# Last layer with weights in the rows, summed on VectorE; parts of the routing and shared work moved between phases

## The diff under test

In the last layer:

- Each row scattered into `slot_x` carries, beside the tags and row numbers, the four weights of its token (WIDE grows from D + 2K to D + 3K). A quad picks its own weight with its own row number, and ScalarE multiplies the results by it while it copies them out of PSUM, one copy for each of two groups of 128 slots instead of one for both. The combination then is three plain additions for a batch, all on VectorE.
- Batch 6's eight scatters are issued at the start of the last phase instead of at the end of attention, and the wait for all scatters at the end of attention is gone. The buffers they need are kept across the phases.
- The columns of batch 0 for the last layer (normalised, transposed, split in halves) are made in attention's last head rounds.
- Batch 7's routing is spread differently over rounds 0 and 1. Within a round the second half of the down projection and the addition to x come one round later. Behind the quads, rounds 5, 6 and 7 each hold the combination of two batches, and two are left after them.

In the first layer the last two routing rounds (6 and 7) come without their shared units; these follow behind the ranks and the table. Small steps of the scale computation lose copies and drains.

Columns and router:

```diff
 DMA = 16
 
...
@@ -223,11 +223,9 @@
 
     def pool_scale(self, pool, b):
         pool.wait_ge(self.var_ready, at(b + 1))
-        pool.tensor_tensor(self.scale_shift[:, 0, :], self.variance[:, :], self.W["half"][:, :], ALU.pow)
-        pool.drain()
-        pool.tensor_tensor(self.scale_shift[:, 1, :], self.minus_mean[:, :], self.scale_shift[:, 0, :], ALU.mult)
-        pool.drain()
-        pool.tensor_copy(self.norm[:, b, :, :], self.scale_shift[:, :, :]).then_inc(self.scale_ready, 1)
+        pool.tensor_tensor(self.norm[:, b, 0, :], self.variance[:, :], self.W["half"][:, :], ALU.pow).then_inc(self.power, 1)
+        pool.wait_ge(self.power, at(b + 1))
+        pool.tensor_tensor(self.norm[:, b, 1, :], self.minus_mean[:, :], self.norm[:, b, 0, :], ALU.mult).then_inc(self.scale_ready, 1)
 
     def act_normalise(self, act, b, n):
 
...
@@ -412,11 +410,11 @@
             dve.tensor_tensor(self.scatter_at[n][:, :], self.slot[:, :], self.lost[:, :], ALU.add).then_inc(self.slots_ready, 1)
             dve.scalar_tensor_tensor(out=self.columns.xn[n][:, :, D:D + K], in0=self.slot[:, :].rearrange("p (j k) -> p j k", k=K),
                                      scalar=float(self.tag), in1=self.lost[:, :].rearrange("p (j k) -> p j k", k=K),
-                                     op0=ALU.add, op1=ALU.add).then_inc(self.tags_ready, 1)
+                                     op0=ALU.add, op1=ALU.add)
             dve.tensor_tensor(self.weight_raw[:, :, :], self.expo[:, :, :], self.expo_rec[:, :].unsqueeze(2).to_broadcast([P, J, K]), ALU.mult)
             dve.drain()
-            dve.tensor_tensor(self.W["weight"][:, b, :], self.weight_raw[:, :, :].rearrange("p j k -> p (j k)"),
-                              self.kept[:, :], ALU.mult)
+            dve.tensor_tensor(self.columns.xn[n][:, :, D + 2 * K:WIDE], self.weight_raw[:, :, :],
+                              self.kept[:, :].rearrange("p (j k) -> p j k", k=K), ALU.mult).then_inc(self.tags_ready, 1)
 
     def pool_dispatch(self, pool, b, n):
 
...
 
-        self.gu_psum, self.y_psum, self.tanh_ready, self.hidden_ready, self.x_added = m.sems(
-            "shared_gu_psum shared_y_psum shared_tanh_ready shared_hidden_ready shared_x_added")
+        self.gu_psum, self.down_psum, self.tanh_ready, self.hidden_ready, self.x_added = m.sems(
+            "shared_gu_psum shared_down_psum shared_tanh_ready shared_hidden_ready shared_x_added")
...
@@ -488,12 +486,11 @@
 
                 mm = pe.matmul(self.ps_y[:, j, :], self.hidden[:, q, j * P:(j + 1) * P], self.W["shared_down"][:, q, :],
                                start=(q == 0 and j == 0), stop=(q == HC - 1), skip_group_check=True)
-        if half == 1:
-            mm.then_inc(self.y_psum, 1)
+        mm.then_inc(self.down_psum, 1)
 
     def dve_add(self, dve, b):
 
-        dve.wait_ge(self.y_psum, at(b + 1))
+        dve.wait_ge(self.down_psum, at(2 * b + 2))
         dve.scalar_tensor_tensor(out=self.W["x"][:, b, :, :], in0=self.ps_y[:, :, :], scalar=0.25,
                                  in1=self.W["x"][:, b, :, :], op0=ALU.mult, op1=ALU.add).then_inc(self.x_added, 1)
 
```

Experts, and the first layer:

```diff
@@ -709,7 +706,11 @@
             if not isinstance(i, int) or self.RING * i + n >= self.SLOTS:
 
                 act.wait_ge(self.routed_dma[n % self.SLOTS], DMA * self.PAIRS * (self.slot_uses(i, n) - 1))
-            act.activation(self.slot_out[n % self.SLOTS][:, :, :], self.ps_y[n % 2][:, :, :], ACT.Copy).then_inc(self.out_ready, 1)
+            act.wait_ge(self.row_ready, self.at(q + 1))
+            for r in range(self.PAIRS):
+                op = act.activation(self.slot_out[n % self.SLOTS][:, r, :], self.ps_y[n % 2][:, r, :], ACT.Copy,
+                                    scale=self.row[n % self.SLOTS][:, r, 1:2])
+            op.then_inc(self.out_ready, 1)
 
         def step(i, n):
             if self.exists(i, n + 1):
...
@@ -764,14 +765,15 @@
             dve.tensor_tensor(self.mine[:, :, :], self.slot_in[r][:, :, D:D + K],
                               W["own_slot"][:, q, :].unsqueeze(2).to_broadcast([P, self.PAIRS, K]), ALU.is_equal)
             dve.drain()
-            dve.tensor_tensor(self.my_rows[:, :, :], self.mine[:, :, :], self.slot_in[r][:, :, D + K:WIDE], ALU.mult)
-            dve.drain()
-            dve.tensor_reduce(self.row[:, :], self.my_rows[:, :, :], AX.X, ALU.add)
+            dve.tensor_tensor(self.my_rows[:, :, :, :], self.mine[:, :, :].unsqueeze(2).to_broadcast([P, self.PAIRS, 2, K]),
+                              self.slot_in[r][:, :, D + K:WIDE].rearrange("p r (v k) -> p r v k", k=K), ALU.mult)
             dve.drain()
             if not isinstance(i, int) or self.RING * i + n >= self.SLOTS:
 
                 dve.wait_ge(self.routed_dma[r], DMA * self.PAIRS * (self.slot_uses(i, n) - 1))
-            dve.tensor_scalar(self.row_at[r][:, :], self.row[:, :], float(NOWHERE), None, ALU.add).then_inc(self.row_ready, 1)
+            dve.tensor_reduce(self.row[r][:, :, :], self.my_rows[:, :, :, :], AX.X, ALU.add)
+            dve.drain()
+            dve.tensor_scalar(self.row_at[r][:, :], self.row[r][:, :, 0], float(NOWHERE), None, ALU.add).then_inc(self.row_ready, 1)
 
         def step(i, n):
...
@@ -804,6 +806,7 @@
     QE, PAIRS, QUADS, SLOTBUFS = 4, 2, E // 4, 4
     RING = 4
     UNITS = 2 * NB
+    DENSE = NB - 2
...
@@ -1167,19 +1167,24 @@
                         to_logits_t(b + 1)
                     if b + 2 < NB:
                         transposes(b + 2)
-                    gate_up(b, 0)
+                    if b < DENSE:
+                        gate_up(b, 0)
                     if b + 1 < NB:
                         to_logits(b + 1)
-                    else:
-                        ranks(b)
-                    gate_up(b, 1)
-                    if b + 1 < NB:
-                        ranks(b)
+                    if b < DENSE:
+                        gate_up(b, 1)
+                    ranks(b)
                     if b > 0:
                         table(b - 1)
+                    if 0 < b <= DENSE:
                         down(b - 1)
+                gate_up(DENSE, 0)
+                gate_up(DENSE, 1)
                 table(NB - 1)
-                down(NB - 1)
+                gate_up(DENSE + 1, 0)
+                gate_up(DENSE + 1, 1)
+                down(DENSE)
+                down(DENSE + 1)
 
                 slot_columns(0)
...
                     tag(b)
-                    unit_tanh(b)
+                    if b < DENSE:
+                        unit_tanh(b)
                     if b == 0:
                         act.wait_ge(W["x_rest_in"], DMA)
                     if b + 3 < NB:
                         normalise(b + 3)
 
+                unit_tanh(DENSE)
+                unit_tanh(DENSE + 1)
...
@@ -1503,9 +1513,12 @@
                     if b % 2 and b > 2:
                         add_shared((b - 3) // 2)
                     place(b)
-                    unit_hidden(b)
+                    if b < DENSE:
+                        unit_hidden(b)
+                unit_hidden(DENSE)
                 tokens()
                 below()
+                unit_hidden(DENSE + 1)
                 add_shared(3)
                 slot_hidden(0)
                 weigh()
...
@@ -1544,8 +1557,8 @@
 
 
     EARLY = 4
-    POOLS = (1, 2, 5)
-    ORDER = (0, 1, 3, 2, 4, 6, 5, 7)
+    AFTER = {4: (), 5: (0, 1), 6: (2, 3), 7: (4, 5)}
+    SUMMED = 6
```

Last layer and attention:

```diff
-        columns1 = Columns(m_route, W, W["norm1"], [m_route.sb(f"xn{n}", [P, J, WIDE]) for n in range(2)],
+        xt = [W["xt0"], [m.sb(f"xt1{part}", [P, C, S], F32R) for part in ("hi", "lo")]]
+        columns = Columns(m, W, W["norm1"], xn, xt, ps_xt[:, :], norm_made=True, made=1)
+        columns1 = Columns(m_route, W, W["norm1"], W["route_xn"],
                            [[m_route.sb(f"xt_{part}", [P, C, S], F32R) for part in ("hi", "lo")]], ps_t[:, :])
         router = Router(m_route, W, columns1, 1, 2, ps_route[:, 0:S], logits_bank, rank_bank)
         shared = Shared(m, W, columns, ps_gu, ps_y)
@@ -1571,8 +1584,9 @@
         size = J * K * D
         gathered = [experts.weights[:, :, :].rearrange("p n w -> p (n w)")[:, b * size:(b + 1) * size].rearrange(
             "p (jk d) -> p jk d", d=D) for b in range(NB)]
-        weight = m.sb("weight", [P, J * K])
-        combined, combined_pool, out_dma = m.sems("combined combined_pool out_dma")
+        sums = m.sb("sums", [P, J, 2, D])
+        total = m.sb("total", [P, J, D])
...
@@ -1596,80 +1610,68 @@
                     sp.dma_start(gathered[b][:, :, :].rearrange("p (j k) d -> p j (k d)", k=K),
                                  W["routed"].rearrange("(b j p k) d -> b p j (k d)", p=P, j=J, k=K)[b]
                                  ).then_inc(gather_dma[b], DMA)
-                for b in ORDER:
-
-                    if b in POOLS:
-                        sp.wait_ge(combined_pool, POOLS.index(b) + 1)
-                    else:
```

(145 more changed lines are left out.)

53 lines of the change are left out of this document (17 added, 36 removed).

## The program it belongs to

```python
def layernorm(x): return (x - mean(x)) / sqrt(var(x) + 1e-5)

def ffn(x):                                   # called twice, on layernorm(x), with the same weights
    flat = x.reshape(N, 256)                  # N = 8 * 256 tokens
    scores = softmax(flat @ Wr + router_bias) # 64 experts
    topk_scores, topk_idx = top_k(scores, 4)
    w = topk_scores / topk_scores.sum(-1)
    pos = running count of tokens per expert, in the order of (token, k)
    valid = pos < 64                          # an expert takes 64 rows, later ones are dropped
    xb[expert, pos] = flat[token]
    h = silu(xb @ Wg) * (xb @ Wu)             # per expert, 256 -> 64
    yb = h @ Wd                               # 64 -> 256
    out[token] += yb[expert, pos] * w * valid
    hs = silu(flat @ Sg) * (flat @ Su)        # two shared experts of width 256, together 512
    return out + sum over the shared experts of hs @ Sd

x = x + 0.5 * ffn(layernorm(x))
x = x + attention(layernorm(x))               # 16 heads of 128, 4 key/value heads, 256 tokens a batch
x = x + 0.5 * ffn(layernorm(x))
```

## Where the time went without the edit

| what | value |
|---|---|
| time, median of 3 runs | 867.83 us (864.71 to 868.79) |
| the profiled execution | 866.08 us, its span 864.2 us |
| busy share: PE, DVE, ACT, POOL | 91%, 71%, 60%, 43% |
| attention | until about 702 us |
| last layer | from about 704 us |
| its quads on TensorE | 754.6 to 803.1 us |

### Profiler output for the unedited kernel

How to read it: one execution, slowest core, us unless ns; L and a number is a source line. 1 busy time by engine, 2 the same in 40 slices (tenths; PEclk the granted TensorE clock), 3 DMA queues, 4 the chain that set the end, 5 groups by cost and what they waited for, 6 DMA issues and landing times. The chain is left out here.

```text
span 864.2 us, 19687 instructions
## 1 busy us (share of the span) xinstructions
PE 783.8 (91%) x6713; PEld 735.4 (85%) x6713; DVE 611.1 (71%) x1603; ACT 519.0 (60%) x1394; POOL 374.1 (43%) x511
## 2 busy tenths in 40 slices
PE   2996999968999999999999999999999949999955
PEld 2896788957899999999999999999999948888855
DVE  5675344646777888888988888888887834555598
ACT  3552444316777877877878878878878732244210
POOL 3677750337530364454444543643022040346382
PEclk9999899989999999999999999999999979999978
DMA  9570697534910001101100100100000039845561
GB/s 291 206 268 14 214 342 238 172 105 161 360 64 1 26 26 51 36 16 45 44 8 30 51 2 22 50 5 13 1 7 5 2 104 310 233 126 163 210 265 49
DMA packets 86340, 93.67 MB, mean 108 GB/s; under 512 B 6840, under 2 KB 78778, under 8 KB 86050
## 3 DMA queue, kind: packets, MB, share of 16 engines
q1 hardware_dynamic: 76832, 72.17, 26.1%
q0 software_dynamic: 9216, 20.11, 7.2%
q10 hardware_dynamic: 194, 0.14, 0.1%
HBM read 63.78 MB, written 38.14 MB: 118 GB/s over the span
## 5 line engine op out<-in xcount | busy, mean ns | idle before, releaser
L427 POOL DMA_INDIRECT slot_x<-route_xn,route_scatter_at x64 | 63.1, 985 | 169.2 <-DVE route_xn L413 152.1
L2098 ACT ACTIVATE attn_prob<-attn_ps_s,attn_neg_max 128x256 f32<-128x256 f32 x256 | 118.6, 470 | 24.2 <-DVE attn_neg_max L2191 23.7
L2119 ACT ACTIVATE attn_ot_hi<-attn_ps_o,all_bias 128x256 fp32r<-128x256 f32 x128 | 60.5, 472 | 64.6 <-PE attn_ps_o L62 63.3
L2196 DVE TENSOR_TENSOR attn_prob_t_lo<-attn_ps_pt,attn_prob_t_hi 128x512 fp32r<-128x512 f32 x128 | 87.3, 682 | 0.5 <-ACT attn_prob_t_hi L2106 0.5
L2191 DVE TENSOR_REDUCE attn_neg_max<-attn_ps_s 128x2 f32<-128x512 f32 x128 | 86.9, 679 | 0.0
L2217 DVE SCALAR_TENSOR_TENSOR attn_ot_lo<-attn_ps_o,all_bias,attn_ot_hi 128x256 fp32r<-128x256 f32 x128 | 61.3, 479 | 33.3 <-ACT attn_ot_hi L2119 32.0
L2002 PE MATMUL attn_ps_pt<-all_ident,attn_prob 128*128 128x128 f32 x512 | 77.1, 273 | 3.3 <-DVE attn_prob L2212 2.7
L2028 PE MATMUL attn_ps_y<-all_wo_hi,attn_ot_lo 128*128 128x256 f32 x256 | 75.8, 296 | 3.4 <-DVE attn_ot_lo L2217 3.2
L2106 ACT ACTIVATE attn_prob_t_hi<-attn_ps_pt 128x512 fp32r<-128x512 f32 x128 | 76.5, 598 | 0.4 <-PE attn_ps_pt L2002 0.4
L61 PE MATMUL attn_ps_o<-attn_prob_t_lo,attn_vals_hi 128*128 128x256 f32 x256 | 72.4, 283 | 0.0
L62 PE MATMUL attn_ps_o<-attn_prob_t_hi,attn_vals_hi 128*128 128x256 f32 x256 | 72.4, 283 | 0.0
(11 more groups left out here) (376 smaller groups left out, 2646.5 us busy)
## 6 DMA issues: line engine op xcount, KB each, us to landing
routed<-all_zeros SPq DMA_DIRECT2D x4, 2048.0 KB, 19.0
experts_weights<-routed SPq DMA_DIRECT2D x8, 1024.0 KB, 13.5
slot_x<-all_zeros SPq DMA_DIRECT2D x3, 1408.0 KB, 10.7
experts_slot_in<-slot_x SPq DMA_DIRECT2D x16, 264.0 KB, 3.1
ffn_weights<-in_L_ffn_Wg SPq DMA_DIRECT2D x16, 256.0 KB, 4.4
ffn_weights<-in_L_ffn_Wu SPq DMA_DIRECT2D x16, 256.0 KB, 4.8
ffn_weights<-in_L_ffn_Wd SPq DMA_DIRECT2D x16, 256.0 KB, 5.8
slot_y<-ffn_slot_out SPq DMA_DIRECT2D x16, 256.0 KB, 5.3
```

Of the source, the lines that this page charges most:

```text
L427: pool.indirect_dma_start(self.W["slot_x"], bass.IndirectOffsetOnAxis(ap=self.scatter_at[n][:, jk:jk + 1], axis=0), self.columns.xn[n][:, ...
L2098: op = act.activation(prob[c % 2][:, j, :], ps_s[c % 2][:, j, :], ACT.Exp, bias=neg_max[c % 2][:, j:j + 1], accum_out=row_sum[c % 2][:, j: ...
L2196: dve.tensor_tensor(prob_t[c % 2][1][:, :, :], ps_pt[c % 2][:, :, :], prob_t[c % 2][0][:, :, :].bitcast(F32), ALU.subtract).then_inc(pt_re ...
```

## Expected

The prediction saw TensorE nearly always busy in mid-attention, and gains at three places where TensorE idles or VectorE sets the end. Terms 8.5 + 0.5 + 5 + 3 = 17 us off 867.8 gave 851 us, range 843 to 859.

## Timing with the edit

Faster: a run takes 2.9% less time than it did.

| | before | after |
|---|---|---|
| time, median | 866.98 us (4 runs) | 841.92 us (841.85 to 842.29, 4 runs) |
| ratio | | 0.9713, 95% interval 0.9688 to 0.9738 |
| span of the profiled execution | 864.2 us | 840.5 us |

A forecast was written before the change was run, and what follows sets the result against it.

The forecast's parts named there:

- the change does nothing there: Middle of attention: TensorE is busy nearly all the time, so the change was given no gain there.
- The moved units of the first layer: First layer: two deferred units, about 3 us each, fill TensorE's gap at 80 to 90 us; GpSimd limits it: minus 3.
- The boundary: Attention to last layer: scatter moved behind, batch 0's columns made early, first round starts around 702 us: minus 8.5 us.
- the half microsecond: At the boundary: products running at the low clock cost one us more, taken off at half: 0.5 us.
- The end: After the experts: VectorE's combining, rounds and store end 35 to 36 us after the gather, against 40: minus 5.
- the wrong anchor: After the experts: the first gather lands at 824.3 us, 12.6 us after its issue, and VectorE combines from there.
- Its own terms, 22, 9 and 3 us: From the gather on: 22 us for all eight batches on VectorE, 9 us of round work, 3 us of store.
- Its estimate of a batch, 2.7 us: Combination on VectorE: one batch without weights needs 2.7 us in three wide adds instead of 3.5 us in eight.
- The named danger: Expert steps: ScalarE's scaled copies wait for VectorE's row numbers; 1.3 us longer in each of sixteen gives 872 us; slower 0.03.
- the prediction's main case: Whole kernel: 851 us, faster with chance 0.94, with no term for ScalarE's wait for the row numbers.

## Looking back

### Why the prediction was too small

The direction was right, the size was not: 17 us forecast, 25 us measured, outside the range of 843 to 859 us. The gain has three main parts: the boundary between attention and the last layer nearly closed (9.4 us up to the quads), drains of GpSimd left the path ahead of the end of attention (8.5 us when changed alone), and the part behind the quads got shorter (7.5 us), most likely because a batch is combined more cheaply. The second was not in the prediction, and it is the main cause of the miss. The third was forecast 2.5 us too small.

The parts come from different runs and do not add up exactly. Up to attention's last product the two profiled traces differ by 7.9 us, where the prediction had 3. That is rather too little: a second trace of the same code of the kernel before has the mark 3.1 us later, and two more traces of the code of the kernel after have it 2.0 and 2.1 us earlier, which makes it about 11 us between the means. Of these, 6 to 8 us are the drains and about 1.5 us the moved units of the first layer; the rest is within what such marks are good to.

**The step that failed: that in the middle of attention "the change does nothing there", and no term for the scale steps.** The diff replaces drains of GpSimd between two steps on two numbers a partition by a semaphore. The prediction took that for nothing. In the trace of the kernel before GpSimd stood 3.44 us at one such drain (ahead of 177.98 us, in the first layer's last part) and 2.98 us at another (ahead of 231.65 us, in attention), each on the path of a normalisation, and TensorE waited 2.3 and 2.0 us directly behind them. With only these steps changed, the kernel before went from 869.11 to 859.99 us, ratio 0.9902 (0.9878 to 0.9927). With only the drains put back, the kernel after was at 0.9772 (0.9744 to 0.9799) of before instead of 0.9676 (0.9649 to 0.9703), on the same chip. The stretch from the aggregation of the moments in the first layer's last part to attention's first product is 14.8 us in the kernel before, 10.5 us in the kernel after and 13.1 us with the drains put back; the stretch from there to attention's last product is 511.3, 508.3 and 510.8 us. The two lines were there to be read, with "issue" as the releaser of a 3 us gap between operations of 0.2 us.

**The moved units of the first layer: 3 us forecast, 1 to 2 us found.** TensorE's busy time at 80 to 90 us rose from 4.0 to 7.8 us, but it lost 1.7 us at 60 to 70 us, where it had been full. The last shared gate/up product of the layer starts at 172.4 to 173.6 us in five traces with the moved units and at 174.0 us with the units put back, so about 1 us of the 3 shows there, and about 1.5 us at the end of attention. With the units put back the kernel after took 843.85 us, ratio 0.9727 (0.9698 to 0.9755), against 0.9713 and 0.9676 for the two measurements of the kernel after. GpSimd was busy 7.7 of 10 us at 60 to 70 us both before and after; the prediction named that limit and still gave the move more than was found.

**The boundary: 9 us forecast, 9.4 us found.** The gap between attention's last product and the first of the last layer fell from 10.5 to 2.2 us, and the rounds up to the quads took another 1.1 us less. In the kernel before, the phase's first weight load came 4.4 us behind the end of attention's last product and the first product 6.1 us behind that load; after it is 1.1 and 1.1 us, so 3.3 us are the moved scatter with its wait and 5.0 us the early columns. With the scatter alone put back ahead of the boundary the gap was 7.5 us, of which only 1.1 us lay behind the load. This term was right, in cause and size. Of the low clock little was won: TensorE was granted 0.59 between 710 and 715 us before, just behind the gap, and 0.66 between 695 and 700 us after; the half microsecond that the forecast had for it was not measured by itself.

**The end: 5 us forecast, 7.5 us found.** The prediction took the arrival at 824.3 us in the chain of waits for the first gather. It was a later one: VectorE had combined its first batch from 815.1 us on, in 3.75 us, and the 13.8 us operation group at 824.3 us was its second. In the kernel after the first combination starts 20.3 us behind the quads' last product (806.8 less 786.5), not the 21.6 us that the wrong anchor gives, and from there it takes 33.7 us to the end, where 35 to 36 were forecast. (Its own terms, 22, 9 and 3 us, add up to 34, not to 35 or 36; with 34 the term would have been 6 us.) Its estimate of a batch, 2.7 us, was near: two batches take 5.7 us in the kernel after and 7.6 us with eight weighted operations each. Over eight batches that is 7.5 us, as much as the whole gain of this part. That the cheaper batch is the cause is argued from this, not shown by a run of its own: the kernel before with all its combinations on VectorE, still weighted, took 868.69 us against 869.11, ratio 0.9994 (0.9979 to 1.0010), and has the same order of the combinations as the kernel after, but needs 60.6 us for this part instead of 54.0. The two differ there in the weights and in the order within a round, and no run parted these two. A cheaper batch pays there because VectorE works from the first combination to its last sum with a single gap of 0.6 us.

**GpSimd beside VectorE: real, but not a gain.** A batch took 13.8 and 7.9 us on VectorE beside GpSimd and 3.75 us alone. That looks like the reason for the better end, and is not: the 14.1 us lost were nearly paid for by the 11.3 us of work that GpSimd took over. With batches 1, 2 and 5 given back to GpSimd as plain sums, the kernel after took 836.90 us, ratio 0.9636 (0.9611 to 0.9660), no slower than without. The Trainium skill, "GPSIMD Engine Reference", section 8 (Key points), says that GpSimd shares its SBUF interfaces with VectorE and that VectorE's instructions with two SBUF inputs contend. The traces agree: with plain sums on both engines, VectorE's sums of two SBUF tensors went from 0.69 us to between 1.6 and 2.7 us, and an operation of the same size that reads PSUM stayed at 0.69 us.

**The named danger: ScalarE's wait for the row numbers.** It exists and costs little. These are ScalarE's waits of the kernel after within the quads:

```profile
ACT experts_slot_out L711 <- DVE experts_row_at L776: 8.6, 8, 1.4
```

ScalarE waits 8.6 us in all for VectorE's row numbers, eight times; but the quads on TensorE take 49.4 us from the first transpose to the last product instead of 48.3. Most of the wait did not reach TensorE, as the prediction's main case assumed; the forecast had no term for the 1.1 us, and that it comes from this wait is not shown.

In sum, by the two profiled traces: -7.9 us up to attention's last product (forecast -3), -9.4 up to the quads (-9), +1.1 in them (0), -7.5 behind them (-5).

### What to carry to other kernels

Read every gap of an engine in a chain of small dependent steps, however small the steps: a drain on GpSimd behind a run of indirect DMAs cost 3 us at two places here and about 1 us at six others, where a semaphore costs 0.1 us, and whoever waits for the result pays for it. When an engine at work beside VectorE slows it, weigh the slowing against the work that it takes over before moving anything. And to find when a transfer first arrives, look for its first user in the timeline of the engine, not for the piece of it that happens to lie on the chain of waits.

### What the hardware showed that was not expected

- A drain of GpSimd held it for 3.44 us in the first layer and 2.98 us (3.62 us in another run of the same lines) in attention, when a run of indirect DMAs had been issued ahead of it, the last 9.1 and 4.6 us before the drain began. Behind eight scatters and the power step the same drain held it for 0.81 to 1.05 us, six times; between plain additions 0.15 us. A wait for a semaphore in its place let the next step follow 0.1 us after the one before. What the drain waits for was not tried.
- VectorE's group of eight weighted operations on 128x256 took 3.75 us alone and 13.77 us beside GpSimd; in the kernel after, with GpSimd idle, every sum of 128x512 took 0.69 us.
- Where GpSimd summed beside it, VectorE's sum of two SBUF tensors that started during an operation of GpSimd ended 0.5 us behind that operation (811.99 behind 811.44 us, 813.68 behind 813.14 us).
- A gap of 2.2 us on TensorE at the boundary, like one of 10.5 us, had products at the lower clock level behind it: the granted clock was 0.66 between 695 and 700 us after the one, 0.59 between 710 and 715 us after the other.
